# A graph network of four blocks: 32 gathered tiles of each pass by source made on TensorE, and the own term's product moved out of two node stages

### What is the reference?

```python
def _L1_gnn_ref(x, src, dst, theta_w, theta_b, phi_w, phi_b):
    theta_x = (x[dst] - x[src]) @ theta_w.T + theta_b
    phi_x = x[src] @ phi_w.T + phi_b
    out = jax.ops.segment_max(jax.nn.relu(theta_x + phi_x), dst, num_segments=3125)
    return jnp.where(jnp.isfinite(out), out, 0.0)

def _L3_gnn_ref(x, src, dst, thetas, phis, gammas, betas):
    for l in range(3):
        xi, xj = x[src], x[dst]
        e = jax.nn.relu((xj - xi) @ thetas[l].T + xi @ phis[l].T)
        agg = jax.ops.segment_max(e, src, num_segments=3125)
        mu, var = agg.mean(axis=0), agg.var(axis=0)
        x = jax.nn.relu((agg - mu) * jax.lax.rsqrt(var + 1e-5) * gammas[l] + betas[l])
    return x
```

### Which lines change?

It has two parts. **Picks:** in `e5`, `e6` and `e7` the last tile of 32 of the 98 groups (`PICKS`: groups 0, 4, 7, 10, ..., a step of three, and four in two places) isn't gathered. DVE lays the tile's node numbers on a diagonal (`lay_out`, seven groups ahead); PE spreads them over all partitions with a matmul of ones; DVE compares them with the node numbers of all 25 tiles, in five operations of 128x640 (`one_hots`, five groups ahead); PE multiplies the 25 one-hot tiles by the 25 tiles of `AGG` in f32, adding up in PSUM (`pick`); `link` reads that instead of a gathered tile. The picks stand ahead of the own term's step in PE's stream. The passes no longer allocate the `mv` banks of PSUM where they don't use them. **Own term:** `n4` and `n6` drop the second product and DVE's `out2`; ACT writes the turned tile to `C` instead of `XT`; and `own_term_beside` computes the product in the pass that follows (`e3`, with the bias as a third matmul of one row, and `e5`), reading `C` and writing over it. For this `batch_norm` too keeps its turned tiles in `C` (as `CT`) instead of `YT`, which makes room for the one-hots.

```diff
 def node_products(..., keep_turned=False):
                     def product(t, slot, _):
                         eng.wait_ge(xt, t + (u + 1))
                         eng.wait_ge(done, t + 2)
+                        here = C[:, t, 0:D] if keep_turned else XT[:, slot, :]
                         for k in range(2):
-                            last = eng.matmul(mps[:, t % 4, 0:D], XT[:, slot, k * P:(k + 1) * P], w1[:, k, :],
+                            last = eng.matmul(mps[:, t % 4, 0:D], here[:, k * P:(k + 1) * P], w1[:, k, :],
                                               start=k == 0, stop=k == 1)
                     def ahead(t, slot, _):
-                        eng.activation(XT[:, slot, :], tps[:, t % 2, 0:D], ACT.Copy).then_inc(xt, 1)
+                        eng.activation(C[:, t, 0:D] if keep_turned else XT[:, slot, :], tps[:, t % 2, 0:D], ACT.Copy).then_inc(xt, 1)
...
-        def edge_pass(name, index, ops, mask, weighted, beside=nothing_beside):
+        def edge_pass(name, index, ops, mask, weighted, beside=nothing_beside, picks=()):
+            pick_of = {g: i for i, g in enumerate(picks)}
+            CH, BITS = 5, NT // 5
+            hot_rows, diag, node_of, key = carve(YBASE, ((2, NT, P), F32), ((2, P), F32), ((NG,), F32), ((NT,), F32))
+                    rows_ps = st.stack.enter_context(nc.psum_tensor(f"{name}_pr", [P, 2, 512], F32))
+                    made_ps = st.stack.enter_context(nc.psum_tensor(f"{name}_pm", [P, 4, 512], F32))
...
@block.gpsimd
-                        for k in range(GT):
+                        for k in range(GT - (g in pick_of)):
...
@block.tensor
+                    def spread_nodes(i):
+                        if i < len(picks):
+                            eng.wait_ge(laid, i + 1)
+                            if i >= 2:
+                                eng.wait_ge(hots, (i - 1) * BITS)
+                            eng.matmul(rows_ps[:, i % 2, 0:P], ones[:, :], diag[:, i % 2, :], start=True, stop=True).then_inc(spread, 1)
+                    def pick(g, q, turn):
+                        if g not in pick_of:
+                            return
+                        i = pick_of[g]
+                        if i == 0:
+                            spread_nodes(0)
+                        spread_nodes(i + 1)
+                        if i >= 4:
+                            eng.wait_ge(linked, (picks[i - 4] + 1) * GT + 8)
+                        for c in range(BITS):
+                            eng.wait_ge(hots, i * BITS + c + 1)
+                            for j in range(c * CH, (c + 1) * CH):
+                                n = P if j < NT - 1 else LAST
+                                last = eng.matmul(made_ps[:, i % 4, 0:D], hot_rows[0:n, i % 2, j, :], AGG[0:n, j, :], start=j == 0, stop=j == NT - 1)
+                            last.then_inc(used, 1)
...
@block.vector
+                                if k == GT - 1 and g in pick_of:
+                                    eng.wait_ge(used, (pick_of[g] + 1) * BITS)
+                                    here = made_ps[:, pick_of[g] % 4, 0:D]
+                    def lay_out(g, q, turn):
+                        if g in pick_of:
+                            i = pick_of[g]
+                            if i >= 2:
+                                eng.wait_ge(spread, i - 1)
+                            eng.tensor_scalar(diag[:, i % 2, :], ident[:, :], node_of[:, g:g + 1], None, ALU.mult).then_inc(laid, 1)
+                    def one_hots(g, q, turn):
+                        if g in pick_of:
+                            i = pick_of[g]
+                            eng.wait_ge(spread, i + 1)
+                            for c in range(BITS):
+                                if i >= 2:
+                                    eng.wait_ge(used, (i - 2) * BITS + c + 1)
+                                at = slice(c * CH, (c + 1) * CH)
+                                eng.tensor_tensor(hot_rows[:, i % 2, at, :], rows_ps[:, i % 2, 0:P].unsqueeze(1).broadcast_to([P, CH, P]),
+                                                  key[:, at].unsqueeze(2).broadcast_to([P, CH, P]), ALU.is_equal).then_inc(hots, 1)
+                    picking = [(lay_out, 7), (one_hots, 5)] if picks else []
-                    pipelined(NG, U, eng, *early, (link, 0), *late, flat=flat, head=0 if flat else U)
+                    pipelined(NG, U, eng, *early, *picking, (link, 0), *late, flat=flat, head=0 if flat else U)
...
+        def nothing_else(eng, t, slot, ps, done):
+            eng.sem_inc(done, 1)
...
-        def own_term_beside(layer):
+        def own_term_beside(w, bias=None):
                             for k in range(2):
-                                last = eng.matmul(own[:, g % 2, 0:D], YT[:, k, g * P:(g + 1) * P], DF3[:, layer, k, :], start=k == 0, stop=k == 1)
+                                last = eng.matmul(own[:, g % 2, 0:D], CT[:, g, k, :], w[:, k, :], start=k == 0, stop=k == 1 and bias is None)
+                            if bias is not None:
+                                last = eng.matmul(own[:, g % 2, 0:D], ones[0:1, :], bias[0:1, :], start=False, stop=True)
...
-            node_products("n4", None, DF1, copy_to(AGG), TH1, out2, table=(AGG, T), norm=(add_bias,), marks=(first_src, flag_src))
-            edge_pass("e3", SRCI, (ALU.add, ALU.max), LOWE, False, order_beside)
+            node_products("n4", None, DF1, copy_to(AGG), None, nothing_else, table=(AGG, T), norm=(add_bias,), marks=(first_src, flag_src),
+                          keep_turned=True)
+            edge_pass("e3", SRCI, (ALU.add, ALU.max), LOWE, False, all_beside(order_beside, own_term_beside(TH1, B1)))
...
+        PICKS = [g for g in range(NG) if g * 32 // NG != (g - 1) * 32 // NG]
-            node_products("n6", None, TH3[:, 0], copy_to(AGG), DF3[:, 0], out2, table=(AGG, T), norm=())
+            node_products("n6", None, TH3[:, 0], copy_to(AGG), None, nothing_else, table=(AGG, T), norm=(), keep_turned=True)
             for l in range(LAYERS):
-                edge_pass(f"e{5 + l}", BYSRC, (ALU.add, ALU.max), LOWE, False, own_term_beside(l) if l else nothing_beside)
+                edge_pass(f"e{5 + l}", BYSRC, (ALU.add, ALU.max), LOWE, False, own_term_beside(DF3[:, l]), picks=PICKS)
```

More of the change, by code:

```diff
@@ L1160, in product @@
                             for k in range(2):
-                                last = eng.matmul(mps[:, t % 4, D:D + n2], XT[:, slot, k * P:(k + 1) * P], w2[:, k, :],
+                                last = eng.matmul(mps[:, t % 4, D:D + n2], here[:, k * P:(k + 1) * P], w2[:, k, :],
                                                   start=k == 0, stop=k == 1)
@@ L1256, in edge_pass @@
                 moved, linked = (st.sem(n) for n in ("moved", "linked"))
-                mv = st.stack.enter_context(nc.psum_tensor(f"{name}_mv", [P, 4, 2 * D], F32))
+                if weighted:
+                    mv = st.stack.enter_context(nc.psum_tensor(f"{name}_mv", [P, 4, 2 * D], F32))
+                if picks:
+                    keyed, laid, spread, hots, used = (st.sem(n) for n in ("keyed", "laid", "spread", "hots", "used"))
+                    rows_ps = st.stack.enter_context(nc.psum_tensor(f"{name}_pr", [P, 2, 512], F32))
+                    made_ps = st.stack.enter_context(nc.psum_tensor(f"{name}_pm", [P, 4, 512], F32))
                 side = beside(st, name)
@@ L1291, in _ @@
                 def _(eng):
+                    def spread_nodes(i):
[19 more added lines that the diff above has]
+                            last.then_inc(used, 1)
                     early, late = beside_on("tensor", eng)
-                    if early or late:
-                        pipelined(NG, U, eng, *early, *late, flat=flat)
+                    steps = [*early, *([(pick, 0)] if picks else []), *late]
+                    if steps:
+                        pipelined(NG, U, eng, *steps, flat=flat)
                     if "tensor_end" in side:
@@ L1409, in _ @@
                             if w1 is not None:
-                                last = eng.matmul(ps[:, t % 4, 0:D], YT[:, k, nodes], w1[:, k, :], start=k == 0, stop=k == 1)
+                                last = eng.matmul(ps[:, t % 4, 0:D], CT[:, t, k, :], w1[:, k, :], start=k == 0, stop=k == 1)
                             else:
-                                last = eng.transpose(ps[:, t % 4, k * P:(k + 1) * P], YT[:, k, nodes], ident[:, :])
+                                last = eng.transpose(ps[:, t % 4, k * P:(k + 1) * P], CT[:, t, k, :], ident[:, :])
                         last.then_inc(made, 1)
@@ L1426, in _ @@
                     for c in range(NT // u):
-                        nodes = slice(c * u * P, (c + 1) * u * P)
                         for k in range(2):
-                            eng.activation(YT[:, k, nodes], YT[:, k, nodes], ACT.Relu, bias=BF[:, k, 1:2], scale=BF[:, k, 0:1]).then_inc(normed, 1)
+                            tiles = CT[:, c * u:(c + 1) * u, k, :]
```

(16 more changed lines are left out.)

24 lines of the change are left out of this document (12 added, 12 removed).

### What did one profiled run look like?

One profiled execution on the slowest core, in us unless ns is written; L12 is line 12 of the kernel. 1 busy time (PEld: TensorE's weight loads), 2 busy tenths in 40 slices (PEclk: granted clock), 3 DMA queues, 4 the chain that ended last, 5 costly groups with the idle time before them and its releaser, 6 DMA issues. The chain is left out here.

```text
span 4966.0 us, 34938 instructions
## 1 busy us (share of the span) xinstructions
PE 1574.0 (32%) x7148; PEld 1058.6 (21%) x7148; DVE 3036.3 (61%) x9035; ACT 1031.2 (21%) x2614; POOL 3316.5 (67%) x3435
## 2 busy tenths in 40 slices
PE   6221075556655566555610002400006000330003
PEld 5110053334433343221310002300005000230003
DVE  5897565656556578999868887633334333433335
ACT  3333334443444431000121111200002000110002
POOL 3777747776577755777667774177775777657774
PEclk8555575556655577555655555755558555665556
DMA  2766636665466634666446663166654666456663
GB/s 86 231 196 221 206 124 210 206 209 176 151 210 206 210 103 137 205 205 207 136 145 220 220 217 127 52 204 206 204 192 137 205 204 205 153 176 204 204 204 120
DMA packets 319655, 898.09 MB, mean 181 GB/s; under 512 B 75371, under 2 KB 111576, under 8 KB 319320
## 3 DMA queue, kind: packets, MB, share of 16 engines
q0 software_dynamic: 161760, 439.40, 31.3%
q1 hardware_dynamic: 157688, 456.53, 24.6%
HBM read 449.86 MB, written 445.80 MB: 180 GB/s over the span
## 5 line engine op out<-in xcount | busy, mean ns | idle before, releaser
L1287 POOL DMA_INDIRECT WORK<-table,SRCI x1568 | 1510.9, 964 | 639.7 <-issue 512.6
L1287 POOL DMA_INDIRECT WORK<-table,BYSRC x1176 | 1148.2, 976 | 572.6 <-issue 438.2
L1336 DVE SCALAR_TENSOR_TENSOR WORK<-WORK,LOWE 128x256 f32<-128x256 f32 x1564 | 762.4, 487 | 968.0 <-DMA WORK<-table,BYSRC 896.1
L1336 DVE SCALAR_TENSOR_TENSOR WORK<-WORK,NST,e_mv 128x256 f32<-128x256 f32 x1173 | 563.1, 480 | 500.5 <-ACT e_mv L1306 268.6
L1306 ACT ACTIVATE e_mv<-WORK,WE 128x256 f32<-128x256 f32 x1176 | 491.3, 463 | 832.8 <-DMA WORK<-table,SRCI 798.2
L990 PE MATMUL bn_ps<-ident,WORK 128*128 128x128 f32 x6 | 2.0, 433 | 1492.1 <-PEq L148 1492.1
L1641 POOL DMA_INDIRECT WORK<-table_attention,SRCI x392 | 373.9, 954 | 119.4 <-issue 117.9
L990 PEld LDWEIGHTS bn_ps<-ident,WORK 128*128 128x128 f32 x6 | 0.9, 204 | 1493.2 <-issue 1493.2
L1418 ACT ACTIVATE WORK<-bn_ps 128x256 f32<-128x256 f32 x3 | 1.2, 384 | 1497.4 <-PE bn_ps L1001 1497.4
L961 PE MATMUL e_hi<-ARENA 128*128 128x392 bf16 x392 | 205.5, 524 | 228.1 <-DVE ARENA L947 228.1
L897 PE MATMUL e_rb<-ARENA 98*128 98x128 bf16 x392 | 114.6, 292 | 444.6 <-ACT ARENA L913 444.6
(11 more groups left out here) (355 smaller groups left out, 4403.6 us busy)
## 6 DMA issues: line engine op xcount, KB each, us to landing
edge_results<-WORK SPq DMA_DIRECT2D x686, 512.0 KB, 3.2
edge_results_attention<-WORK SPq DMA_DIRECT2D x98, 544.0 KB, 3.2
WORK<-table,SRCI POOLq DMA_INDIRECT x1568, 2.9
table<-ARENA SPq DMA_DIRECT2D x35, 640.0 KB, 3.2
WORK<-table,BYSRC POOLq DMA_INDIRECT x1176, 2.9
WORK<-table_attention,SRCI POOLq DMA_INDIRECT x392, 3.1
table_attention<-ARENA SPq DMA_DIRECT2D x5, 660.0 KB, 3.4
X<-in_x SPq DMA_DIRECT2D x4, 640.0 KB
```

The source lines that it names most:

```text
L1287: eng.indirect_dma_start(G[:, q * GT + k, 0:D], None, T, bass.IndirectOffsetOnAxis(ap=index[:, t:t + 1], axis=0)).then_inc(got[q].sem, 16)
L1336: eng.scalar_tensor_tensor(O[:, q % OB, k, :], behind, mask[:, ds(g * GT + k, 1)], here, op0, op1).then_inc(linked, 1)
```

### What were the times without the change?

| | us |
|---|---|
| median of three runs | 4959.2 |
| the profiled execution's own time | 4967.77 |
| its span, first to last instruction | 4966.0 |
| busy in the span: POOL | 3316.5 (67%) |
| DVE | 3036.3 (61%) |
| PE | 1574.0 (32%) |
| ACT | 1031.2 (21%) |
| mean granted TensorE clock (1 is 2.4 GHz) | 0.567 |

### What was expected?

POOL's issue of gathers, 1.280 us each, was taken to bound the passes. 4967.8 - 122.9 - 28 = 4817, plus 3 us for heads, gave 4820 us for the profiled execution and 4811 us for the median; range 4795 to 4855.

### Did it help?

Change in run time: -3.2%.

The kernel after takes 4796.4 us (median of eight, 4791.5 to 4804.8), the kernel before beside it 4959.6 us (median of eight, 4951.8 to 4965.4): a ratio of 0.9675, 95% interval 0.9665 to 0.9686, or 163.2 us less. The forecast was 4811 us, 148 less; the stated range was 4795 to 4855. The profiled execution of after took 4795.4 us itself.

The account below looks back on a forecast made before the run.

Parts of the forecast that it names:

- Picks, what goes: In passes e5 to e7: 32 fewer gathers each at 1.280 us, 41.0 us a pass, 122.9 us in all.
- Picks, on DVE: In each pick: five 128x640 comparisons at 0.82 us, 4.4 us with the diagonal, hidden behind POOL's gathers.
- Picks, on PE: In each pick: 10.8 us plus 0.4 spread, 13.8 with own term, 4% under POOL; cost 0, at worst a few us.
- Node stages: In n4 and n6: taking the own term out saves 28 us together, bounds 0 and 43 us.
- Own term into `e3`: In that pass: three more f32 matmuls per group on PE, taken as 0, bounds 0 and 7 us.
- Heads: At the heads of four passes: 3 us added for what is late there.
- The low clock: Rival: PE stays at the low clock in the picks and bounds the passes, 5690 us in all; chance 0.05.
- the heads: Rival: PE loses its 4% in the first 25 groups, about half a pass's gain, 4870 us; chance 0.09.
- that rival: Rival: in n4 and n6 another chain of the same length takes over, no gain, 4839 us; chance 0.10.
- The port rival: Rival: in e5 to e7 DVE's comparisons keep POOL from issuing gathers, 90 us a pass, 5201 us; chance 0.04.

Follow-up runs that it names:

- e5: A pass of the kernel, not a run: 392 gathers before, 360 after; first to last gather 500.55 us before, 456.00 us after.
- e6: A pass of the kernel, not a run: 392 gathers before, 360 after; first to last gather 499.71 us before, 455.76 us after.
- e7: A pass of the kernel, not a run: 392 gathers before, 360 after; first to last gather 502.17 us before, 457.09 us after.
- added_only: The kernel after, but all 392 gathers a pass kept, picks computed and waited for, gathered tile linked instead: 4924.7 us, ratio to before 0.9937.
- e0, e2: A pass of the kernel, not a run: its links read PSUM; 392 gathers, within 492.4 to 495.1 us.
- the sixth experiment: The kernel after, but ACT copies each spread row to SBUF, so comparisons have two SBUF inputs: 4876.0 us in one run.
- compare_sbuf: The kernel after, but DVE's comparisons read the spread row from SBUF, copied there by ACT, instead of PSUM: 4876.0 us in one run.
- link_psum: The kernel before, but in e5 to e7 the links read a zeroed PSUM buffer instead of the gathered tile: 4919.0 us, one run.

### Why was the prediction right, and where a term was off?

**Picks, what goes.** Forecast 122.9 us for the three passes; measured 133.6. The gathers themselves gave 122.5 (`added_only` against after). The other 11 us are a term that the sum did not have: with the picks' work on DVE fewer gathers are caught by a link, 153 for 207, which shortens the passes by 3.7 us each. That the comparisons do it by moving the links in time is the reading that fits; no run sets the links alone apart. I had put the effect of that work on POOL at nothing, with no gain among the bounds, so this is the step that was off, and it accounts for most of the 15 us between forecast and median. The median, 4796.4, lies just below the 4798 to 4825 that I gave the forecast itself, and 1.4 us inside the stated range.

**Picks, on DVE.** Forecast 0.82 us a comparison; five take 3.74 us. Hidden, as `added_only` shows.

**Picks, on PE.** Forecast 11.2 us with the spread and 13.8 with three own-term tiles; 11.41 and 13.99 measured. The margin under POOL's 14.3 us is 2%, not 4%, in the first 25 groups. And 14.3 is a mean: there the picks come every three groups but once, and three groups with a pick are 11 gathers, 11 x 1.27 = 13.97 us, as long as PE takes. So PE, late at the head, catches nothing up until the own term ends; it then makes a pick in 11.4 us, and has its first gap 201 us into the pass. The slack of six sets carried that, and no wait of POOL longer than 0.3 us came of it. The first pick begins 5.4 us into the pass (forecast 6.5), ends at 18.5 (20) and takes 2 us more than the later ones, as the rows of `e6` had it for a start at the low clock. The clock was to be near 1.00: it is 0.96, then 0.91 in the part where PE has gaps of 1 to 8 us between picks; with 36 picks and no gap it is 1.00 from 3230 to 3580 us.

**Node stages.** Forecast 28 us (13 and 15); 11.5 and 15.3 in the traces, 27.2 for the parts alone. `n4`'s tile was to take 1.94 us and takes 2.03. The wait left in `n6` is DVE's for ACT's copy of the product (0.32 us in every second tile).

**Own term into `e3`.** Forecast 0, bound 7: 501.36 and 501.44 us from first to last gather. The clock there is 0.63 for 0.51 before.

**Heads.** Forecast 3 us; nothing shows. The waits for PE are DVE's and lie inside the slack.

**The rivals.** The low clock and the heads didn't come. The parts hold the node stages' gain, so that rival fell too. The port rival fell in its size (5201 us), but my argument against it was a blind one: I compared a gather of `e3` with one of `e5`, and both have DVE operations with two inputs from SBUF beside them. (The 391 POOL instructions of `e3` in those rows are also 384 gathers and 7 others, as that window starts 10 us into the pass; the comparison holds by the passes' 501.36 and 500.55 us for 392 gathers.) The passes to compare with were `e0` to `e2`, whose links read PSUM and which take 492.4 to 495.1 us for the same 392 gathers, against 501.36 in `e3`. Of the 26 to 29 gathers over 1.05 us that `e1` and `e2` have, nearly all start in an operation with two inputs from SBUF, a one-hot tile (line 263 of before). And the trace of `e3`, which I had called as a witness against the rule, bears it out: 53 of its 392 gathers in before are over 1.05 us. What saved the change from a price is that its comparisons read one input from PSUM. The prediction had not weighed that, so this was luck: with both inputs in SBUF they would have cost 80 of the 163 us. The Trainium skill, SBUF — State Buffer, section "SBUF: two separate sides", names beside perf modes a DVE operation "with two SBUF inputs", against a GpSimd operation that reads SBUF; a gather's list of indices lies there. The runs agree: 976 ns to 945 when the links' second input comes from PSUM, 967 ns in after to 1.16 and 1.50 us beside comparisons from SBUF. The section also says that the pair is held for the whole instruction by whichever starts first, and that the other is fully blocked. That too agrees: a caught gather is longer by just what is left of the operation, less 0.126 us, and one that starts within 0.1 us of a link's start takes its 0.945 us. The 90 us a pass of my rival, and the 131 us of the sixth experiment, were too large because I had POOL stand still through all five comparisons, where a gather is held once, by one of them.

### What carries over to other kernels?

Where one engine's issue bounds a pass, work moved to idle engines is worth just the issue it replaces, until the next engine's sum crosses it; make that sum with the measured repeat (spread, start and low clock included), because the last two picks, past the balance, cost 57 us where the four before them had gained 6 at most. Run the added work once with nothing taken away: it separates the gain from side effects, here 122.5 us from 11. When two cures both seem to work, as here other inputs and no stores, sort the single events of the trace by what runs when they start; a mean over the pass could not tell them apart. And when DVE works beside gathers of GpSimd, let one of its two inputs come from PSUM, even if an idle engine has to copy it there.

### What did the runs show of the hardware?

- A gather of 128 rows takes 0.945 us of POOL. If it starts more than 0.1 us behind the start of a DVE operation with two inputs from SBUF and more than 0.15 us ahead of its end, it is longer by the rest of that operation less 0.126 us: 207 of 207 such gathers in the three passes of before (to 1.20 us, links of 0.49 us each), 435 of 435 in `compare_sbuf` (to 1.59 us, comparisons of 0.81 us as recorded singly).
- With one of the two inputs in PSUM this doesn't happen: none of 223 gathers that start so beside a comparison of after, and 945 ns on the mean for the 1176 gathers of `link_psum`, against 976.
- Leaving out SP's stores takes the effect away (946 ns for 976) by timing alone: 8 gathers are caught instead of 207, and those 8 are long.
- f32 matmuls of 128x256, 50 records in a row, take 11.15 us at 2.4 GHz, and a run of picks with 0.26 us for the spread between them has a granted clock of 1.00 (with 36 picks, from 3230 to 3580 us).
- The 50 matmuls in the attention's combination averaged from 473 to 681 ns in fourteen kernels with equal code there: each execution has the clock rise at another one of them (in before the records go from 0.65 and 0.79 us to 0.39 and 0.47 behind the 42nd, in after behind the 26th). That makes 5 of the 172 us between the two profiled executions.
